# A fused attention and feed-forward kernel: first load split, warm matmuls added, instruction order of all engines changed

## The edit

The first load of `w_head` is cut in two: the centring matrix and Wq come first, on the old semaphore, and the first 256 columns of the transposed x follow under a new one, for which `a_q(0)` waits. `warm_start` is called six times, not twice. With the five fixed calls ahead of the list that is eleven. The order of the calls is new on TensorE, VectorE, ScalarE and GpSimd; only extracts of it stand here. Three waits are added that the new order needs (`s_wguard`, `s_wrec`, `s_attn1`). No operation of the computation is added or dropped.

```diff
-            sp.dma_start(w_head[:, 0:XT0 + W[0]], head[:, 0:XT0 + W[0]]).then_inc(s_head[0], 16)
+            sp.dma_start(w_head[:, 0:XT0], head[:, 0:XT0]).then_inc(s_head[0], 16)
+            sp.dma_start(w_head[:, XT0:XT0 + W[0]], head[:, XT0:XT0 + W[0]]).then_inc(s_first, 16)
             sp.dma_start(X[:, 0:FIRST[1], :], xv[:, 0:FIRST[1], :]).then_inc(s_x[0], 16)
...
             def a_q(c):
                 if c == 0:
+                    pe.wait_ge(s_first, 16)
                     pe.wait_ge(s_wq, 1)
                 if c >= 1:
                     pe.wait_ge(s_head[1], 16)
                     pe.wait_ge(s_vprod0, c)
+                    pe.wait_ge(s_attn1, c)
```

The start of TensorE's list:

```diff
             wq_center(0)
-            a_q(0)
             a_kv_first(0)
             a_kv_first(1)
+            a_q(0)
             warm_start(0)
-            router_center(0)
             a_kv(1)
             warm_start(1)
+            warm_start(2)
+            warm_start(3)
+            router_center(0)
+            warm_start(4)
             a_kv(2)
+            warm_start(5)
+            gate_center(0)
             a_kv(3)
-            wx_center(0)
-            gate_center(0)
-            eo_product(0)
+            up_center(0)
+            gate_center(1)
             a_q(1)
             a_val(0, 0)
             a_val(1, 0)
             a_wo(0)
-            up_center(0)
-            gate_center(1)
             up_center(1)
+            eo_product(0)
+            eo_product(1)
             b_xnT(0)
+            wx_center(0)
+            b_logits(0)
             u1_center(0)
-            b_logits(0)
-            keys_product(0)
             b_gate(0, 0)
             b_up(0, 0)
```

The tail of TensorE's list:

```diff
             d_ff(0, 2)
-            b_down(2, 3)
             b_down(3, 3)
             d_ff(1, 2)
             c_xT(3)
-            warm_tail(0)
             c_xT(4)
             c_scores(3)
             c_scores(4)
             d_q(0, 2)
             d_q(1, 2)
-            warm_tail(1)
+            warm_tail(0)
             c_pT(3)
-            warm_tail(2)
             c_pT(4)
             c_av(3)
+            d_v2(2)
             c_av(4)
-            d_v2(2)
+            warm_tail(1)
+            warm_tail(2)
             d_xnT(3)
             d_xnT(4)
             d_ff(0, 3)
             d_ff(1, 3)
             d_ff(0, 4)
             d_w2(0, 3)
+            d_w2(1, 3)
             d_ff(1, 4)
-            d_w2(1, 3)
             d_w2(2, 3)
             d_w2(3, 3)
             d_w2(0, 4)
```

The start of ScalarE's list and of VectorE's:

```diff
             wq_copy(0)
-            a_q1(0)
             kv_copy_first(0)
             kv_copy_first(1)
+            a_q1(0)
+            a_exp(0)
+            load_exp(0)
+            router_copy(0)
             gate_tanh(0)
-            router_copy(0)
             kv_copy(1)
-            a_exp(0)
+            gate_copy(0)
+            a_q1(1)
+            up_copy(0)
             kv_copy(2)
             kv_copy(3)
-            wx_copy(0)
-            load_exp(1)
             wo_scale(0)
-            a_q1(1)
             a_valT(0)
-            gate_copy(0)
-            v2_scale(0)
-            eo_copy(0)
-            up_copy(0)
...
+            norm_stats("A", 0)
+            norm_aggregate("A", 0)
             a_score_product(0)
-            norm_stats("A", 0)
             a_scores0(0)
-            norm_aggregate("A", 0)
             a_scores1(0)
             a_softmax_max(0)
             a_softmax_shift(0)
...
             a_value_product(0)
             a_value0(0)
             a_value_share(0)
+            a_score_product(1)
             norm_stats("A", 1)
-            a_score_product(1)
+            norm_stats("A", 2)
             norm_aggregate("A", 1)
+            a_scores0(1)
             a_out(0)
             norm_stats("B", 0)
             norm_aggregate("B", 0)
```

More of the change, by code:

```diff
@@ L196, in program @@
         qT = sb("qT", [P, CT])
+        s_first = sem("s_first")
         s_head = [sem("s_head0"), sem("s_head1")]
@@ L468, in _ @@
             attn_product(1)
+            down_scale(0)
             rstd("B", 0)
             rstd("A", 1)
-            down_scale(0)
             down_scale(1)
+            rstd("A", 2)
             attn_value_product(1)
             value_fold(1)
-            down_scale(2)
             attn_product(2)
@@ L478, in _ @@
             rstd("B", 1)
-            rstd("A", 2)
+            down_scale(2)
             down_scale(3)
             pool_hidden(1, 0)
+            pool_hidden(3, 0)
             attn_value_product(2)
             value_fold(2)
+            rstd("C", 0)
+            attn_product(3)
+            attn_fold(3)
+            rstd("B", 2)
             rstd("A", 3)
[L485 to L489, removed]
             pool_hidden(1, 1)
+            rstd("D", 0)
             pool_hidden(3, 1)
-            rstd("D", 0)
             attn_value_product(3)
             value_fold(3)
+            add_b2(0)
             rstd("C", 1)
             rstd("B", 3)
-            add_b2(0)
             pool_hidden(1, 2)
+            pool_hidden(3, 2)
+            rstd("D", 1)
+            rstd("C", 2)
             add_b2(1)
-            rstd("D", 1)
-            pool_hidden(3, 2)
             score_pieces(3)
-            rstd("C", 2)
             rstd("D", 2)
+            rstd("C", 3)
             add_b2(2)
-            rstd("C", 3)
             rstd("C", 4)
@@ L721, in b_weight_sum @@
                 dve.wait_ge(s_picked, c + 1)
+                if c >= 1:
+                    dve.wait_ge(s_wguard, c)
                 V.tensor_reduce(r_sum[:, 0:SIZES[c]], r_weight[:, 0:SIZES[c], 0:EXPERTS], AX.X, ALU.add).then_inc(s_wsum, 1)
@@ L725, in b_sum_guard @@
                 dve.wait_ge(s_wsum, c + 1)
+                if c >= 1:
+                    dve.wait_ge(s_wrec, c)
                 V.tensor_scalar(r_sume[:, 0:SIZES[c]], r_sum[:, 0:SIZES[c]], 1e-20, None, ALU.add).then_inc(s_wguard, 1)
@@ L811, in _ @@
             norm_aggregate("B", 0)
-            a_scores0(1)
             a_scores1(1)
+            norm_aggregate("A", 2)
             a_softmax_max(1)
+            norm_stats("A", 3)
             a_softmax_shift(1)
+            norm_aggregate("A", 3)
+            a_softmax_sum(1)
+            a_softmax_rec(1)
             b_sigmoid_denominator(0)
             b_sigmoid(0)
-            a_softmax_sum(1)
             b_choice_scores(0)
             b_pair_sums(0)
-            a_softmax_rec(1)
             b_group_scores(0)
@@ L829, in _ @@
             b_mask_experts(0)
+            a_value_product(1)
+            b_top_experts(0)
             b_glu(0, 0)
-            b_top_experts(0)
-            a_value_product(1)
             b_cut_top(0)
@@ L835, in _ @@
             b_chosen_scores(0)
-            b_glu(1, 0)
-            b_weight_sum(0)
             a_value0(1)
             a_value1(1)
-            b_glu(2, 0)
-            norm_stats("A", 2)
             a_score_product(2)
+            b_glu(1, 0)
             a_out(1)
             norm_stats("B", 1)
-            norm_aggregate("A", 2)
             norm_aggregate("B", 1)
+            b_glu(2, 0)
             a_scores0(2)
-            norm_stats("A", 3)
             a_scores1(2)
             a_softmax_max(2)
-            b_sum_guard(0)
[L852 to L860, removed]
+            a_softmax_shift(2)
+            b_glu(3, 0)
+            a_softmax_sum(2)
+            a_softmax_rec(2)
+            b_sigmoid_denominator(1)
+            b_hidden(0, 0)
+            b_sigmoid(1)
+            b_choice_scores(1)
+            b_weight_sum(0)
+            b_pair_sums(1)
+            b_sum_guard(0)
             b_group_scores(1)
-            a_softmax_rec(2)
+            a_softmax_norm0(2)
             b_group_beats(1)
+            b_hidden(2, 0)
             b_group_ties(1)
-            b_hidden(2, 0)
+            a_value_product(2)
             b_group_ranks(1)
-            a_softmax_norm0(2)
+            b_sum_reciprocal(0)
             b_group_masks(1)
@@ L870, in _ @@
             b_mask_experts(1)
-            b_glu(0, 1)
+            a_value0(2)
             b_top_experts(1)
-            a_value_product(2)
+            b_out(0)
             b_cut_top(1)
@@ L876, in _ @@
             b_chosen_scores(1)
+            norm_stats("C", 0)
+            b_weight_sum(1)
+            b_glu(0, 1)
+            b_sum_guard(1)
+            norm_aggregate("C", 0)
+            a_value1(2)
+            a_score_product(3)
             b_glu(1, 1)
-            a_value0(2)
-            a_value1(2)
+            c_align(0)
+            a_out(2)
+            c_max(0)
+            norm_stats("B", 2)
             b_glu(2, 1)
[L881 to L885, removed]
             norm_aggregate("B", 2)
-            norm_stats("C", 0)
             a_scores0(3)
-            norm_aggregate("C", 0)
+            a_scores1(3)
+            c_sum_reciprocal(0)
+            a_softmax_max(3)
             b_glu(3, 1)
[L891 to L894, removed]
+            c_out(0)
             a_softmax_shift(3)
+            norm_stats("D", 0)
```

(214 more changed lines are left out.)

## The program it belongs to

```python
x = x + tanh(g_xattn[0]) * attention_over_8x8(ln(x), ctx, Wq, Wk, Wv, Wo)   # A: per token, an 8 by 8 softmax over 16 heads
x = x + tanh(g_ffn[0])   * experts(ln(x), router, w_gate, w_up, w_down)    # B: 16 experts, top 4 of 2 of 4 groups
x = x + tanh(g_xattn[1]) * softmax(e(ln(x)) @ e(ctx).T) @ ctx              # C: e(v) = v @ W.T + b, sequences of 64
x = x + tanh(g_ffn[1])   * (gelu(ln(x) @ U1 @ V1 + b1) @ U2 @ V2 + b2)     # D: rank 32
# experts: out += combine[:, e] * ((silu(x @ w_gate[e].T) * (x @ w_up[e].T)) @ w_down[e].T), for every e
```

## The kernel as it stood

| | |
|---|---|
| time, median of 3 runs | 111.92 us (111.88 to 113.91) |
| profiled execution, its time | 111.96 us |
| its span | 110.2 us |
| mean granted TensorE clock | 0.985 |
| busy: PE, PEld | 103.1 us (94%), 79.7 us (72%) |
| busy: DVE, ACT, POOL | 80.5 us (73%), 68.3 us (62%), 54.2 us (49%) |
| instructions | 2011 |
| warm matmuls (L1309) | x30, 9.4 us busy |

### Its profile

The page is one execution under the profiler, slowest core; times in us unless marked ns, Lnnn a source line. Parts: engine busy times, 40 slices in busy tenths (PEclk is TensorE's granted clock), DMA queues, the critical chain, the costliest instruction groups (busy, mean ns, idle before and its releaser), DMA issues.

```text
span 110.2 us, 2011 instructions
## 1 busy us (share of the span) xinstructions
PE 103.1 (94%) x583; PEld 79.7 (72%) x583; DVE 80.5 (73%) x271; ACT 68.3 (62%) x156; POOL 54.2 (49%) x67
## 2 busy tenths in 40 slices
PE   7899199899999999999999999999999999989499
PEld 6676149437775586889689786679988698945396
DVE  0049796597999989999999999749987684455311
ACT  0532520779363499460798395976698959399670
POOL 7038134491899950999850796295802022030600
PEclk9999958999999999999999999999999999999999
DMA  2979992000000970006900003921000001000101
GB/s 48 395 233 354 328 321 88 0 0 0 3 12 3 218 163 0 0 6 164 213 10 3 3 6 105 228 54 48 0 0 0 0 9 51 0 0 0 48 6 48
DMA packets 8811, 8.72 MB, mean 79 GB/s; under 512 B 1168, under 2 KB 7744, under 8 KB 8800
## 3 DMA queue, kind: packets, MB, share of 16 engines
q1 hardware_dynamic: 8224, 7.79, 25.8%
q10 hardware_dynamic: 576, 0.80, 2.1%
HBM read 8.01 MB, written 0.57 MB: 78 GB/s over the span
## 4 chain that ended last, share of the span: by engine, by line
PE 69%; DVE 10%; issue 9%; ACT 6%; POOL 5%; POOLq 0%; DVEq 0%; ACTq 0%
PE psY L1513 13%; PE psG L1455 11%; PE psU L1468 10%; PE psG L1309 6%; PE psL L1565 5%; POOL prod L293 2%; PE psA L1442 2%; PE psL L1547 2%; PE psA L1430 2%; PE psA L1436 1%; POOL prod L323 1%; PE psL L1531 1%; DVE prod L293 1%; PE psL L1572 1%; ACT L1162 1%
## 5 line engine op out<-in xcount | busy, mean ns | idle before, releaser
L1455 PE MATMUL psG<-xnTB,w_gate 128*128 128x256 f32 x64 | 16.8, 385 | 0.0
L1468 PE MATMUL psU<-xnTB,w_up 128*128 128x256 f32 x64 | 16.7, 383 | 0.0
L1513 PE MATMUL psY<-w_down,hid 128*128 128x128 f32 x128 | 16.6, 276 | 0.0
L1513 PEld LDWEIGHTS psY<-w_down,hid 128*128 128x128 f32 x128 | 15.6, 192 | 0.7 <-issue 0.4
L1154 ACT ACTIVATE gated<-psG 128x512 f32<-128x512 f32 x16 | 9.5, 595 | 9.7 <-PE psG L1455 9.5
L293 POOL TENSOR_TENSOR prod<-q,kv 128x1024 f32<-128x1024 f32 x4 | 9.4, 2344 | 8.0 <-ACT kv L1043 4.7
L1468 PEld LDWEIGHTS psU<-xnTB,w_up 128*128 128x128 f32 x64 | 11.4, 190 | 2.6 <-issue 1.2
L1455 PEld LDWEIGHTS psG<-xnTB,w_gate 128*128 128x128 f32 x64 | 11.2, 190 | 2.8 <-issue 1.7
L736 DVE TENSOR_TENSOR glu<-gated,psU 128x512 f32<-128x512 f32 x16 | 10.7, 672 | 1.6 <-PE psU L1468 1.5
L293 DVE TENSOR_TENSOR prod<-psQ,kv 128x1024 f32<-128x1024 f32 x4 | 4.9, 1214 | 8.0 <-ACT kv L1043 7.0
L315 POOL TENSOR_TENSOR prod<-attn,kv 128x1024 f32<-128x1024 f32 x3 | 7.1, 2364 | 6.9 <-DVE attn L588 6.9
(11 more groups left out here) (213 smaller groups left out, 238.6 us busy)
## 6 DMA issues: line engine op xcount, KB each, us to landing
shares<-shares_out SPq DMA_DIRECT2D x12, 256.0 KB, 5.0
X<-in_x SPq DMA_DIRECT2D x4, 128.0 KB, 6.8
w_gate<-in_experts_in SPq DMA_DIRECT2D x1, 512.0 KB, 8.2
w_up<-in_experts_in SPq DMA_DIRECT2D x1, 512.0 KB, 9.1
w_down<-in_experts_out SPq DMA_DIRECT2D x1, 512.0 KB, 9.4
ctxM<-in_ctx_m SPq DMA_DIRECT2D x1, 512.0 KB, 5.6
w_kv<-in_ctx_kv ACTq DMA_DIRECT2D x1, 384.0 KB, 4.6
w_head<-in_head SPq DMA_DIRECT2D x1, 384.0 KB, 5.4
```

The costliest lines, as they stand in the source:

```text
L1455: ins = T.matmul(psG[:, q * W[c]:(q + 1) * W[c]], w_gate[:, pair * P:(pair + 1) * P], xnT["B"][:, 0:W[c]], start=True, stop=True)
L1468: ins = T.matmul(psU[:, q * W[c]:(q + 1) * W[c]], w_up[:, pair * P:(pair + 1) * P], xnT["B"][:, 0:W[c]], start=True, stop=True)
L1513: ins = T.matmul(psY[:, t * D:(t + 1) * D], hid[:, k % 2, q * W[c] + t * P:q * W[c] + (t + 1) * P], w_down[:, PER_STEP[c] * k + q, :], sta ...
```

## Expected

The prediction took TensorE to set the pace in the middle (busy 19.93 of 20 us), leaving gains only before it. It summed 111.9 - 1.0 (clock and queries) - 0.5 (split load) = 110.4 us, range 108.9 to 111.9 us.

## On the chip

Change in run time: +2.4%.

The changed kernel takes 114.55 us (median of 4 runs, 114.28 to 115.35) where the kernel before takes 112.02 us: slower, by a ratio of 1.0242 with a 95% interval from 1.0177 to 1.0307. Ratios compare executions within 1.5% of the fastest of their kernel, while medians and ranges count every execution, also slower ones at a lower granted clock.

The account below looks back on a forecast made before the run.

Parts of the forecast that it names:

- the split load: At the start: half the bytes come alone, so the first centring starts before 4.54 us; estimated gain 0.5 us.
- The step that failed: Middle, 30 to 50 us: TensorE is busy 19.93 of 20 us, so reordering can hardly remove work; no gain counted.
- part of a head start: Middle: VectorE, busy 19.09 of 20 us, may lose some time gained earlier, or better interleaving gain a little more; unsized.
- a way to be wrong: Middle: the new order makes VectorE or ScalarE block TensorE, ending at 112.5 us; slower by over 2% given 0.07.
- The clock term: First attention chain: queries ahead of eo, warm matmuls and earlier w_gate centring hold the clock; 17.64 - 16.67 = 1.0 us gained.
- The tail: Behind the last b_down: work, waits and eight warm matmuls stay the same; predicted gain 0.

Follow-up runs that it names:

- run whose keys product waited 1.3 us: The changed kernel up to the first expert matmul, from there on the order of the kernel before; median 115.9 us, 113.09 to 116.57 us.

## Afterwards

### Why the prediction was wrong

The forecast was 110.4 us, with 1.0 us gained by a held clock and queries placed ahead, 0.5 us by the split load, and nothing lost behind them. Measured were 114.55 us against 112.02 us.

**The main cause: the new order between the transposes (`b_xnT`) of chunk 1 and those of chunk 2.** TensorE needs 19.11 us for that stretch (36.97 to 56.08 us), 16.04 us before the change (37.82 to 53.86 us). With the new start and the old order behind it the stretch takes 15.93 us and the kernel 112.81 us; with the old start and the new order behind it, 19.19 us and 116.29 us. These two runs changed everything behind the first expert matmuls; that the loss sits in this stretch is read from their traces. About 2.0 us of the 3.1 us are idle time of TensorE (it stands 2.21 us there, 0.19 us before); the rest is work that the new list places in this stretch (a preparation called beo, scores and transposes of stage C, less one keys product). It is not given back: from chunk 2's transposes to chunk 3's both kernels need 18.4 us, since TensorE, with 0.9 us less to do, stands 0.9 us, most of it (0.8 us) from 70 to 75 us.

**The step that failed** is that in the middle the new order "can move work but hardly remove any", with only "part of a head start" at risk. A full TensorE was read as a stage that can't get worse. As the two lists read, it was full because matmuls whose operands are long ready (the down products of chunk 0, a keys product) stood between those that wait for VectorE. The new list spends them early: all four down products run before the first up product of chunk 1, which starts at 46.3 us where it started at 40.7 us, and later two up products stand side by side on one PSUM bank, with a wait of 1.05 us for VectorE's glu (its product of the gate and up results, which reads that bank). This wait was read from the traces; no run took it away alone, so what it costs is not shown. The prediction did name the mechanism as a way to be wrong, a new order that lets VectorE block TensorE in the middle, but sized it at 112.5 us, 2 us too little, and gave a slowdown of over 2% a chance of 0.07.

**One stall is shown by a run.** VectorE's r_weight (the instruction that writes the experts' weights of chunk 1, for which TensorE waits) took 1.26 us, not 0.19 us, because it started 0.05 us behind a GpSimd fold (47.18 + 1.27 = 48.45 us; r_weight ended at 48.49 us). With one 0.6 us call (`b_out(0)`) moved from ahead of it to behind it, TensorE's 1.08 us wait went and the kernel took 113.49 us, 1.06 us less.

**The clock term: right in kind, 0.8 us, not 1.0 us, and little of it arrives.** The prediction gave 1.0 us to warm matmuls and an earlier centring of w_gate that hold the clock, with the queries ahead of the eo product. The clock held at 1.00, and the gap between the last operand of the first attention chain and the matmuls that accumulate it shrank from 0.97 to 0.15 us; but the operand itself came 0.42 us later. Of a head start there little reaches the expert matmuls: in the run with `b_out(0)` moved these accumulating matmuls started at 16.80 us, 0.44 us earlier than in the changed kernel, and chunk 0's transposes at 22.98 us, only 0.06 us earlier. With the four added warm matmuls taken out of the new start (and the old order behind it), the clock fell to 0.81 and chunk 0's transposes came 1.4 us later. The same four-instruction groups of matmuls take 1.91 us at the lower clock and 1.03 us at the higher, with one of 1.45 us where it changes, all in the run whose keys product waited 1.3 us. The Trainium skill, "TensorE: Matmul & The Clock Gate", section "What's actually happening", gives the two states 1.2 and 2.4 GHz, set by how busy the array has been recently; these rows agree with two rates.

**The split load: predicted 0.5 us, got nothing.** The prediction let the first centring (of Wq) start before 4.54 us, since half the bytes come alone. It started at 5.16 us. Its load did land sooner, at 0.72 + 3.1 = 3.8 us where the whole one landed at 0.72 + 3.6 = 4.3 us. But neither centring waits for its load; each waits behind the five fixed `warm` calls, which end at 4.70 us in the trace before and at 5.37 us after (5.2 to 5.4 us in all six kernels of the experiments too, one of them with the old start). With the load whole again the centring still started at 5.16 us and the kernel took 114.11 us, 0.4 us less and within the noise of the changed kernel. So the start reached chunk 0's transposes 0.3 us ahead, not 1.5 us. The fixed warm matmuls took 0.7 us longer, with their number the same, because TensorE ran slowly for longer. These are the last five of the ten instructions, before and after:

```profile
3.03 1.67 PE L1309 MATMUL psG<-const-float32-0.0 128*128 128x256 f32 x5
```

```profile
3.03 2.34 PE L1315 MATMUL psG<-const-float32-0.0 128*128 128x256 f32 x5
```

The centring behind them takes 0.64 us instead of 0.38 us too. The windows give a granted clock of 1.00 there in both traces, so this slow rate is read from the lengths alone. Why it lasted longer stays open; it differs between kernels with the same start.

**The tail: near.** The prediction gave 0 to the part behind the last down product. From its end to the end of the span the kernel before needs 14.55 us and the changed one 14.90 us: TensorE waits 0.86 us, not 0.43 us, for ScalarE's copy ahead of the scores of unit 3. From these scores on both need 12.6 us.

### What to carry to other kernels

On an engine that is 99% busy, look at what makes it so: list the instructions that wait for nothing and stand between those that wait. A new order may spend this stock too early; the traces here read that way, though no run tested it alone. To find where a reordered kernel loses, take a few instructions that stand in both versions in the same order and compare their times; here four sets of transposes and one product near the end put a loss of 3.1 us into one stretch of 19 us. A hybrid (new start, old rest) needs a look at its seam first, since one wait of 1.3 us there cost the clock as well.

### What the runs showed of the hardware

A short VectorE instruction that reads two operands from SBUF can wait out a whole GpSimd instruction, and the profile books this as its own busy time: r_weight took 1.26, 0.51 and 0.19 us, and each of the two long ones ended 0.04 to 0.05 us behind the GpSimd instruction beside it. In the run with `b_out(0)` moved, r_weight met only the tail of one, and took the 0.51 us. In the trace before, the same happened to another one:

```profile
77.86 1.27 POOL L443 TENSOR_TENSOR hid<-glu,shares 128x512 f32<-128x512 f32 x1 [0.28 <-issue]
77.97 1.22 DVE L670 COPY_PREDICATED r_gt<-earlier_s,r_ge 128x32 f32<-128x32 int32 x1
```

It takes 0.20 us elsewhere. The Trainium skill, "SBUF — State Buffer", section "SBUF: two separate sides", describes the port pair that VectorE and GpSimd share as "an exclusive lock, not a bandwidth split", which a VectorE instruction with two SBUF inputs needs against a GpSimd one that reads SBUF, and whoever starts first keeps. The traces agree, with a start 0.05 us behind the fold (after) or 0.06 us ahead of it (before) deciding over 1.07 us of r_weight.

One fall of the clock was dearer than the wait ahead of it. In the run whose keys product waited 1.3 us, the granted clock was 0.57 from 25 to 30 us, and the next four groups of matmuls took 6.56 us from start to start (26.36 to 32.92 us) where such groups take 0.86 to 0.96 us each at the higher clock: about 3 us lost. The one execution of that kernel with a mean clock of 1.00 took 113.09 us, the other three 115.66 us or more. In the changed kernel TensorE's waits of 1.08 and 1.05 us left the clock at 1.00.
